# A product of the first layer with its transposes inside, a swapped matmul and a moved addition in a four-layer graph network

### What does this kernel compute?

```python
# layer 0, after the layer norm and ReLU
messages = x[col] * fsum
agg = jax.ops.segment_sum(messages, row, num_segments=x.shape[0])
out = jax.nn.softplus(agg @ Wi1 + bi1) @ Wi2 + bi2
# layer 3, eight heads
h = (x @ W).reshape(n, H, C)
alpha = jax.nn.leaky_relu(a_src[src] + a_dst[dst], NEG_SLOPE)
ex = jnp.exp(alpha - amax[dst])
denom = jax.ops.segment_sum(ex, dst, num_segments=n)
w = ex / (denom[dst] + 1e-16)
msg = h[src] * w[:, :, None]
out = jax.ops.segment_sum(msg, dst, num_segments=n)
```

### What does the change do?

The matmul of the source pass has its operands swapped, so the sums come out node by feature. The softplus product transposes each tile on TensorE first, and ScalarE copies the result from PSUM to SBUF, one group ahead of the product. In the attention pass `add_sums` of the half before moves from behind the scaling of the rows to the place ahead of the wait for the exponentials; with one head there is no scaling there, and its order is as before.

```diff
--- before.py
+++ after.py
@@ -1137,8 +1137,8 @@
 
             flat = [t[:, :, :].rearrange("p b f -> p (b f)") for t in (XI, Y)]
             words = GN * P
-            ready, in_hid, z_out, absolute, exps, logs, halves, prod, taken, steps = (
-                sem(n) for n in ("ready", "in_hid", "z_out", "absolute", "exps", "logs", "halves",
+            ready, turned, turned_sb, in_hid, z_out, absolute, exps, logs, halves, prod, taken, steps = (
+                sem(n) for n in ("ready", "turned", "turned_sb", "in_hid", "z_out", "absolute", "exps", "logs", "halves",
                                  "prod", "taken", "steps"))
             half_groups = (0, NG // 2, NG)
             half = [slice(half_groups[n] * words, min(half_groups[n + 1] * words, NBP * P)) for n in range(2)]
@@ -1169,14 +1169,23 @@
 
                 @block.tensor
                 def _(pe):
-                    for g in range(NG):
+                    def turn(g):
                         pe.wait_ge(ready, g + 1)
                         if g >= 2:
+                            pe.wait_ge(turned_sb, g - 1)
+                        for j in range(tiles_of(g)):
+                            ins = nc.tensor.transpose(bank[g % 2][:, j * P:j * P + P], src[:, g * GN + j, 0:D], ident[:, :])
+                        ins.then_inc(turned, 1)
+                    turn(0)
+                    for g in range(NG):
+                        if g + 1 < NG:
+                            turn(g + 1)
+                        pe.wait_ge(turned_sb, g + 1)
+                        if g >= 2:
 
                             pe.wait_ge(z_out, g - 1)
                             pe.wait_ge(absolute, g - 1)
-                        nc.tensor.matmul(part_of(bank[2 + g % 2], g).rearrange("p (j f) -> p j f", f=D), w1[:, :], src[:, group(g), 0:D],
-                                         start=True, stop=True).then_inc(in_hid, 1)
+                        nc.tensor.matmul(part_of(bank[2 + g % 2], g), w1[:, :], part_of(stT[g % 2], g), start=True, stop=True).then_inc(in_hid, 1)
                     for g in range(NG):
                         pe.wait_ge(halves, 1 if g < half_groups[1] else 2)
                         if g >= 2:
@@ -1190,7 +1199,15 @@
 
                 @block.scalar
                 def _(act):
+                    def copy(g):
+                        act.wait_ge(turned, g + 1)
+                        if g >= 2:
+                            act.wait_ge(in_hid, g - 1)
+                        nc.scalar.copy(part_of(stT[g % 2], g), part_of(bank[g % 2], g)).then_inc(turned_sb, 1)
+                    copy(0)
                     for g in range(NG):
+                        if g + 1 < NG:
+                            copy(g + 1)
                         act.wait_ge(in_hid, g + 1)
 
                         act.wait_ge(z_out, g + 1)
@@ -1589,7 +1606,7 @@
 
                                 pe.wait_ge(added, (n - 1) * pairs)
                             for j in range(G):
-                                ins = nc.tensor.matmul(pair_at(q, j // 2), by_tile[q][:, j, 0:D], tiles_of_half(onehots[q])[:, j, :],
+                                ins = nc.tensor.matmul(pair_at(q, j // 2), tiles_of_half(onehots[q])[:, j, :], by_tile[q][:, j, 0:D],
                                                        start=j % 2 == 0, stop=j % 2 == 1)
                             ins.then_inc(summed, 1)
                     looped(pe, rounds, body)
@@ -1724,6 +1741,8 @@
                         st.then(nc.vector.tensor_tensor(zz, zz, ps[:, :, heads:2 * heads], ALU.subtract))
 
                         nc.vector.tensor_scalar(zz, zz, 0.0, None, ALU.min).then_inc(logits, 1)
+                        if known(n, 1):
+                            add_sums(dve, n - 1, q - 1, two_sets, sums[0:1], acc_of_d, summed_w, pe_done, n + 1, added)
                         if heads > 1:
                             dve.wait_ge(probs, (n + 1) * exps)
                             split = "p j (k c) -> p j k c"
@@ -1731,8 +1750,6 @@
                                                     ring[q][:, :, 0:D].rearrange(split, c=c),
                                                     weights(q).unsqueeze(3).to_broadcast([P, G, heads, c]),
                                                     ALU.mult).then_inc(msg_ready, 1)
-                        if known(n, 1):
-                            add_sums(dve, n - 1, q - 1, two_sets, sums[0:1], acc_of_d, summed_w, pe_done, n + 1, added)
                     for n in range(HALVES):
                         half(n // DEEP, n % DEEP, n)
                     add_sums(dve, HALVES - 1, DEEP - 1, two_sets, sums[0:1], acc_of_d, summed_w, pe_done, HALVES + 1, added)
```

More of the change, by code:

```diff
@@ L1171, in _ @@
                 def _(pe):
+                    def turn(g):
+                        pe.wait_ge(ready, g + 1)
+                        if g >= 2:
[4 more added lines that the diff above has]
+                    turn(0)
                     for g in range(NG):
-                        pe.wait_ge(ready, g + 1)
+                        if g + 1 < NG:
+                            turn(g + 1)
+                        pe.wait_ge(turned_sb, g + 1)
                         if g >= 2:
```

### What does the profiler show before the change?

The page is one execution under the profiler, slowest core; times in us unless marked ns, Lnnn a source line. Parts: engine busy times, 40 slices in busy tenths (PEclk is TensorE's granted clock), DMA queues, the critical chain, the costliest instruction groups (busy, mean ns, idle before and its releaser), DMA issues. The chain is left out here.

```text
span 7080.8 us, 68452 instructions
## 1 busy us (share of the span) xinstructions
PE 3257.1 (46%) x17113; PEld 2909.0 (41%) x17113; DVE 3173.9 (45%) x9819; ACT 1618.1 (23%) x4073; POOL 4911.8 (69%) x5207
## 2 busy tenths in 40 slices
PE   5000001455444954444434444445777775444444
PEld 2000001444444944444434444434666674444443
DVE  8999511223223653333353333345333336544545
ACT  6000001122122832222232222223222223000000
POOL 4777776777777727777747777754777772777776
PEclk9555555666666976555565556557777667656665
DMA  6333333444444824444434444433444441444444
GB/s 239 101 116 116 116 116 104 162 158 160 159 159 165 283 77 132 134 134 130 133 96 130 134 130 133 134 94 118 134 137 135 136 136 55 137 135 133 136 136 115
DMA packets 508196, 953.46 MB, mean 135 GB/s; under 512 B 203738, under 2 KB 238897, under 8 KB 507812
## 3 DMA queue, kind: packets, MB, share of 16 engines
q1 hardware_dynamic: 350150, 642.35, 26.8%
q0 software_dynamic: 157664, 306.73, 16.6%
HBM read 674.23 MB, written 274.45 MB: 134 GB/s over the span
## 5 line engine op out<-in xcount | busy, mean ns | idle before, releaser
L1610 POOL DMA_INDIRECT edge_buf<-node_table,ixr x1664 | 1572.0, 945 | 608.2 <-issue 506.8
L1610 POOL DMA_INDIRECT Y<-node_table,ixr x1652 | 1559.3, 944 | 503.6 <-issue 503.6
L1290 DVE TENSOR_TENSOR ACC<-ACC,bank 128x129 f32 (+2 forms) x3316 | 966.8, 292 | 536.5 <-issue 133.2
L1461 POOL DMA_INDIRECT layer_messages<-edge_buf,ixr x829 | 794.2, 958 | 291.7 <-issue 262.6
L1773 PE MATMUL bank<-adc,turned_buf 128*128 x2487 | 339.5, 195 | 1412.7 <-DVE z L1726 851.2
L491 POOL DMA_INDIRECT edge_records<-edge_buf x782 | 752.9, 963 | 256.5 <-issue 236.7
L1773 PEld LDWEIGHTS bank<-adc,turned_buf 128*128 128x128 bf16 x2487 | 255.5, 103 | 1550.9 <-issue 1498.3
L1274 PE MATMUL bank<-Y 128*128 128x129 f32 (+2 forms) x3304 | 750.1, 417 | 158.0 <-ACT Y L1759 104.7
L1274 PE MATMUL bank<-edge_buf,Y 128*128 128x129 f32 (+2 forms) x3328 | 758.6, 418 | 134.8 <-ACT edge_buf L1759 106.4
L1274 PEld LDWEIGHTS bank<-Y 128*128 128x128 f32 x3304 | 701.0, 319 | 180.9 <-issue 172.2
L1274 PEld LDWEIGHTS bank<-edge_buf,Y 128*128 128x128 f32 x3328 | 710.2, 321 | 156.6 <-issue 155.8
(11 more groups left out here) (317 smaller groups left out, 5156.6 us busy)
## 6 DMA issues: line engine op xcount, KB each, us to landing
Y<-onehots SPq DMA_DIRECT2D x416, 512.0 KB
turned_buf<-onehots_turned SPq DMA_DIRECT2D x312, 256.0 KB
edge_buf<-edge_records SPq DMA_DIRECT2D x208, 288.0 KB, 3.1
layer_messages<-ACC SPq DMA_DIRECT2D x28, 2112.0 KB
onehots<-Y SPq DMA_DIRECT2D x104, 512.0 KB
XI<-layer_messages SPq DMA_DIRECT2D x84, 528.0 KB, 4.7
edge_records<-XI SPq DMA_DIRECT2D x1, 29952.0 KB, 82.6
onehots_turned<-turned_buf SPq DMA_DIRECT2D x104, 256.0 KB
```

The source lines that it names most:

```text
L1290: nc.vector.tensor_tensor(acc, acc, places.at(q, j, w), ALU.add).then_inc(added, 1)
L1461: pool.indirect_dma_start(msg_d, bass.IndirectOffsetOnAxis(ap=ixr[h][:, j:j + 1], axis=0), rows[h][:, j, 0:MW], None).then_inc(sent[h], 16)
L1610: pool.indirect_dma_start(ring[q][:, j, 0:w], None, table, bass.IndirectOffsetOnAxis(ap=ixr[q][:, j:j + 1], axis=0)).then_inc(rows_in[q], 16)
```

### How fast was the old version?

| | |
|---|---|
| median of three | 7082.47 us (7082.2 to 7083.52) |
| profiled execution, its own time | 7082.47 us |
| its span | 7080.8 us |
| busy: TensorE matmul, weight load | 46%, 41% |
| busy: VectorE, ScalarE, GpSimd | 45%, 23%, 69% |
| pass over source nodes of layer 0 | 2277 to 2488 us |
| softplus product | 2489 to 2545 us |
| eight-head pass | 6030 to 7055 us |

### What was predicted before the run?

It took TensorE to bound the source pass and GpSimd's gathers the eight-head attention pass, with the softplus stage wholly on the path. 7082.5 + 6.5 (softplus) + 4 (tail) = 7093 us, range 7086 to 7104 us.

### What happened to the run time?

The kernel now needs 0.53% more time.

The changed kernel takes 7121.91 us (median of five, 7117.48 to 7122.98) beside 7082.47 us, a ratio of 1.0053 with an interval of 1.004 to 1.0067. That is 39 us longer; the forecast was 7093 us. The profiled execution took 7118.53 us with a span of 7116.8 us, 36.0 us more than the span before, and the traces say where these 36.0 us lie.

The account below looks back on a forecast made before the run.

Parts of the forecast that it names:

- The softplus product: Softplus stage, wholly on the path: 1.9 us a group, 13 times 0.4 us, plus 1.3 us pipeline fill; +6.5 us.
- The step that failed: Eight-head attention pass, steady state: gathers on GpSimd pace the loop, so scaling after 3.28 us of additions costs nothing.
- The tail: End of the eight-head pass: additions ahead of the last scaling, 3.28 - 0.65 + 1, +4 us once.
- The swapped matmul: Source pass on TensorE: swapping operands keeps both at 128 columns and keeps every wait; 0 us.
- The way named as the strongest to a slower end: Attention pass: moved additions meet the gathers' descriptor writing, 0.1 us for each of 104 halves, adding 10 us, 7103 us.

### Why was the prediction wrong?

**The main cause.** The eight-head pass takes 30.0 us longer in the profiled executions, of 36.0 us in all, because the moved additions turned slack into a ring. The additions wait for the sums of the half before, the scaling comes after the additions, TensorE's picks (small matmuls that fetch terms for the logits of the half two later) and sums come after the scaling, and the next additions wait for those sums. In the changed kernel's trace one turn is 3.20 us of additions, 2.00 us from the start of the scaling to the picks, 1.17 us of picks, 3.70 us of sums and 0.14 us of release: 10.21 us, more than the 10.0 us that eight gathers on GpSimd take (796 gathers in 995 us before). In the middle of the pass a half took 10.24 us instead of 10.00 us, which is 23.5 us; the opening halves added 3.0 us and the last half 3.5 us. With the additions put back the kernel took 7084.17 us; with the additions at the new place but of the half two before, 7088.25 us; with TensorE's sums ahead of its picks, 7090.21 us; and with each sum done twice, 7357.47 us under the new order and 7089.58 us under the old.

**The step that failed.** The prediction said that in the steady state the scaling behind the additions costs nothing, since the gathers pace the loop, and put the whole middle of the pass at 0. It counted the additions' wait for the sums of the half before only once, at the end of the pass, and never followed what that wait does when it comes back in every half. The middle took 23.5 us more, and the whole stretch between the first and the last exponentials 30.0 us. In the old order the wait was harmless, as these rows from the middle of the old pass show:

```profile
6411.65 1.22 DVE L1730 TENSOR_TENSOR Y<-Y,bank 128x1024 f32<-128x1024 f32 x1 [0.65 <-ACT Y L1754]
6412.78 3.28 DVE L1290 TENSOR_TENSOR ACC<-ACC,bank 128x136 f32 x8
6413.67 1.13 PE L1773 MATMUL bank<-adc,turned_buf 128*128 x8 [5.19 <-DVE Y L1730]
6414.70 3.90 PE L1274 MATMUL bank<-Y 128*128 128x136 f32 x16
...
6422.91 2.00 DVE L1290 TENSOR_TENSOR ACC<-ACC,bank 128x136 f32 x5
```

The sums end at 6418.60 us, 4.3 us before VectorE adds them. That slack was no proof, since the move delays the sums themselves: they now come after additions as well. The price of the ring stood in the same rows: 3.28 us of additions, 2.02 us from the start of the scaling to the picks, 1.03 us from there to the sums and 3.90 us of sums are 10.2 us, above the 10.0 us of the gathers.

**The tail.** The prediction put +4 us on the end of the pass: 3.28 us of additions, less 0.65 us, and about 1 us of waiting for the sums. From the last exponential to the end of the span it became 4.7 us longer (33.05 to 37.73 us). The reason held, since the last scaling stands behind the additions, but the size came out partly by luck. The additions waited 2.88 us for the sums, not 1 us, so the last scaling began 6.05 us behind its exponential instead of 0.61 us. Behind the scaling 0.7 us came back: the very last additions began 4.22 us after it instead of 4.96 us, as they no longer queue behind those of the half before. The 3.5 us by which the last half came later is not in these numbers.

**The softplus product.** It was put at +6.5 us: 0.4 us for each of 13 groups and 1.3 us to fill the pipeline. With the additions put back the kernel took 2.1 us more than the one before, an interval of -4 to +9 us. In the trace of the change the second product of layer 0 starts 1.39 us later (2526.34 instead of 2524.95 us), though the source pass had ended 0.46 us earlier, so the stage itself took 1.85 us more. Both terms were too large. A group took 1.60 us instead of 1.50 us, not the estimated 1.9 us, and from the last addition of the source pass to the first group's scaling it was 3.91 us instead of 3.51 us, 0.4 us more and not 1.3 us. The waits of 0.2 us on either side were added to TensorE's 1.57 us, but the transposes of the next group go into the waits of this one, so they hardly count.

**The swapped matmul.** It was put at nothing. 1339 instructions had taken 156.7 us and 1340 took 156.4 us, and the kernel with the additions put back, which keeps this part, lost no more than the 2.1 us above. No run changed this part alone, but nothing on record speaks against the step.

**The way named as the strongest to a slower end.** The prediction feared that additions at the new place meet the gathers' descriptor writing, 0.1 us a half. In the pass a gather took 945 ns before and 944 ns after, and 98% of the idle time ahead of it is still its own issue. With the additions at the new place, but of the half two before, a half took 9.87 us on average, as in the kernel before (9.88 us). So the named way did not happen, and the kernel became slower for another reason. The Trainium skill, in "Trainium Architecture — The Big Picture", section "What this means for kernel authors", says that on the engine side of SBUF only the port pair that VectorE and GpSimd share contends, as an exclusive lock; no lock shows in these gathers' rows.

**What the clock adds.** In the ring TensorE works 4.9 us and then stands idle for 5.3 us, and it starts the turn at half clock. Over the idle stretch ahead of the rows below (6418.10 to 6423.30 us) the granted clock was 0.78 on average; it had fallen to 0.50 when the picks began. These are three stretches of one turn of the changed kernel: the picks, the first and the second part of the sums. Columns are the window and its length, then busy us of TensorE matmul, weight load, VectorE, ScalarE and GpSimd with counts, the granted clock, DMA share and GB/s.

```profile
6423.30:6424.45 1.15, 1.05 (x8) 0.82 (x8) 0.92 (x3) 0.13 (x1) 0.94 (x1) 0.50 0.33 75
6424.45:6426.40 1.95, 1.95 (x10) 1.95 (x10) 0.00 (x0) 0.55 (x3) 1.52 (x2) 0.50 0.30 63
6426.40:6428.20 1.80, 1.80 (x10) 1.59 (x8) 0.00 (x0) 0.00 (x0) 1.31 (x2) 0.61 0.18 48
```

A clock of 0.50 is 1.2 GHz. The source pass, at a granted clock of 1.00 (2.4 GHz), issued such an instruction with 128 columns every 0.117 us. The sums have 136, so I estimate 2.0 us for 16 of them where the ring had 3.70 us. At the full clock one turn would then be 8.5 us (10.21 - 3.70 + 2.0), under the gathers' 10.0 us, and I estimate that the change would have cost little more than its tail; no run tested that. The Trainium skill, in "TensorE: Matmul & The Clock Gate", section "What's actually happening", says that the throttled clock is the default and that activity releases it. The rows agree: 0.50 behind the idle 5.3 us, higher only in the last part of the work.

### What carries over to other kernels?

Before an instruction with a wait is moved, follow the wait through every engine until it comes back to the same instruction, and compare that ring with the period of what paces the loop now; here 10.2 us against 10.0 us. Slack read off the old timeline is no proof, since the move delays the very work that is waited for. An order in which VectorE first hands TensorE the new half and then adds the old one keeps the two side by side: with it, doing every sum twice, which made a half 2.26 us longer in the ring, cost 0.01 us a half.

### What did the runs show of the hardware?

Extra TensorE work in a stage where it stands idle for half of the time can pay for part of itself. In the changed kernel, doing each pick (a small matmul that fetches terms for the logits, ahead of the sums) twice added 30.9 us of picks over 995 us, and the unchanged sums behind them took 21.8 us less (a mean of 411 ns instead of 430 ns). The granted clock over the last stretch of a half's sums was 0.77 and 0.69 in two halves, against 0.65 and 0.61 with single picks. So the kernel's time stayed at 7119.89 us beside 7121.91 us. The second pass over the picks was also cheap, 0.32 us for eight beside 1.1 us for the first eight; that the first pass is paced by the register work ahead of each pick is a likely reason, but it was not tested.
